# One tile of a depthwise convolution moved from TensorE to GpSimd, ScalarE and VectorE, with the step list set anew

## The chip, the cores and the metric

The kernel runs on all 8 cores of one Trainium2 chip. Each core takes 2 of the 16 images and works alone, with its own TensorE (PE), VectorE (DVE), ScalarE (ACT), GpSimd (POOL) and SyncE (SP, which here only issues copies). The metric is the device time in microseconds of the slowest core, and the median over several runs.

## What is computed

Two layers, one after the other, on x of 16 x 128 channels x 32 x 32:

```python
# Layer 0: self-attention over the 1024 positions, 8 heads of 16
qkv = xs @ W_proj + b_proj
w = softmax(einsum('bshd,bthd->bsth', q, k) * SCALE, axis=2)
x = einsum('bsth,bthd->bshd', w, v) @ W_out + b_out + xs
# Layer 1: linear attention on raw and convolved q, k, v
qkv = conv1x1(x, w_qkv)                        # 384 channels: three tiles of 128
agg = conv1x1(depthwise5x5(qkv, w_dw), w_pw)   # 25 taps per channel
q, k, v = relu(q), relu(k), [v; 1]             # of qkv and of agg
out = (v k^T) q, divided by its last row
x = x + conv1x1(out, w_proj)
```

The change is in `depthwise5x5`: each of its 384 channels is a sum of 25 shifted copies of the image, each times one weight.

## The kernel before

**Stages.** A front (to about 29 us) loads, projects the first queries and keys and finds the first row maxima. Then come 64 slots of attention. In each slot TensorE makes scores (L1177), ScalarE takes their exponential (L1278), and TensorE multiplies by the values (`weigh`, L1193). Beside the slots run 256 `mx` steps: TensorE computes scores in bf16 (L1154) and VectorE takes the maximum of 512 columns (L1462), which a later group of slots needs. After the last slot (about 276 us) comes what the list calls "Behind all attention".

**The second layer** is laid in between. When a chunk of an image has left attention (`wout`), TensorE makes its q, k and v tiles (`qkv`, tiles 0, 1 and 2 of 128 channels), ScalarE copies them into a padded image, and the depthwise convolution can begin on them. It is cut into pieces of rows: image 0 into two (448 and 576 columns), image 1 into three (448, 256 and 320 columns). A tile of a piece is worked in one of two ways:

- On TensorE: `STACKS` names the pieces and tiles for it. `load_conv` copies the padded image into a stack of four row shifts (16 copies on SP's queue, L831), and a `conv` unit (L1041) does 20 taps in 20 matmuls per part, four column groups side by side. VectorE evacuates it (L1398) and adds tap 20 in the same instruction. Taps 21 to 24 are steps `dve` or `pool`. The last stack (`BUILT`) is made by `lift` units instead of copies.
- Without TensorE: all 25 taps are steps `dve` or `pool`.

**A step `dve.b.c.t`** is one VectorE instruction on image b, piece c, tile t: accumulator = image x weight + accumulator, both inputs in SBUF (L1491; tap 0 without the sum, L1488). **A step `pool.b.c.t`** is a product on ScalarE (L1332) and, but for tap 0, an addition on GpSimd (L930). The taps of one tile form a chain, each on the accumulator that the one before wrote; GpSimd's products lie in a ring of three.

**The order** is written out by hand: `SCHEDULE` is one list of steps, and each engine does its own steps in the order of the list, waiting on semaphores. Steps of different engines that stand side by side in the list need not run together. `mx`, `weigh`, `scores` and the taps are numbered by their place; `qkv.1.4` is unit 4 of image 1 (tile 1, second chunk), `conv.1.8` is image 1, piece 1, tile 1, and `conv.1.10` tile 2 of that piece. The aggregated layer then takes the taps' sums: `aq` (tile 0), `anm` (tiles 1 and 2), `avk`, `aden`, `anum`, `adiv`, `proj`, `store`, and the same with r for the raw side.

**Queues that matter.** A `load_conv` waits until the conv units of the stack before have been read, then issues its 16 copies; `mx_rows` (L852) brings maxima into the query stack for a group of slots; both are SP's. `load_stack` (L779, L782) is SP's too.

Of the kernel before, what the change touches and what calls it, by code (L numbers as in the profile page):

```python
# [1518 lines left out]
```

## Time and profile before

| what | value |
|---|---|
| median of 3 runs | 340.46 us (339.23 to 340.85) |
| the profiled execution | 340.55 us |
| its span, first to last instruction, slowest core (core 0) | 338.8 us |
| spans of the 8 cores | 336.2 to 338.8 us |
| granted TensorE clock, mean of each core | 0.995 to 1.000 |
| busy: TensorE, VectorE, ScalarE, GpSimd | 95%, 85%, 71%, 47% of the span |

Times in the rows are microseconds from the span's first instruction, durations of one instruction are nanoseconds where a row says "mean". A row of the timeline merges neighbouring instructions of one engine and line (xN) and names the form of the first; in square brackets stands the idle time before it and what ended that. An engine that an instruction blocks while it is under way counts as busy.

### The profile page before, as it was taken

Reading aid. Unit: us, or ns where it says so; the run is one execution under the profiler, and the core shown is the slowest. Engines: PE = TensorE matmul, PEld = TensorE weight load, DVE = VectorE, ACT = ScalarE, POOL = GpSimd, SP = SyncE. Lnnn points to the kernel's source line nnn. Section 1 sums busy time; section 2 is a strip of 40 time slices with the busy share of each in tenths; the row PEclk is TensorE's granted clock in tenths of the full one; section 3 lists DMA queues with packets and bytes.
Section 4 is the critical chain, followed back from the end, with each engine's and each line's share of the span. In section 5 each row is a group of like instructions: output and inputs, shape, how many; then the busy total and the mean of one; then the engine's idle time right before and its main releaser. Section 6 shows DMA issues by size and latency. Waiting matters only on the chain.

```text
span 338.8 us, 6677 instructions; the slowest of 8 cores (336.2 to 338.8 us)
## 1 busy us (share of the span) xinstructions
PE 323.0 (95%) x2381; PEld 154.8 (46%) x2381; DVE 289.1 (85%) x516; ACT 239.6 (71%) x369; POOL 160.4 (47%) x146
## 2 busy tenths in 40 slices
...
GB/s 141 90 100 104 57 60 117 21 0 0 5 8 117 72 49 3 1 49 0 88 72 1 4 78 80 0 3 1 153 96 4 3 87 54 2 0 3 33 32 62
DMA packets 16615, 15.66 MB, mean 46 GB/s; under 512 B 6590, under 2 KB 13126, under 8 KB 16582
## 3 DMA queue, kind: packets, MB, share of 16 engines
...
q10 hardware_dynamic: 622, 0.10, 0.3%
q14 instruction: 14, 0.11, 0.1%
HBM read 1.76 MB, written 1.05 MB: 8 GB/s over the span
## 4 chain that ended last, share of the span: by engine, by line
PE 61%; DVE 25%; issue 4%; DMA 3%; SPq 3%; POOL 3%; ACT 1%; ACTq 0%; DVEq 0%; POOLq 0%
PE o_ps L1193 15%; PE st L1177 12%; DVE mx_half L1462 11%; PE mxs L1154 10%; DVE dw L1491 7%; PE misc L1041 6%; PE misc L1009 3%; POOL dw L930 3%; DMA bq<-in_L_conv_b_proj 2%; PE misc L1154 1%; PE misc L1003 1%; DMA q_stack<-dw 1%; SPq L782 1%; SPq L779 1%; PE mxs L1146 1%
## 5 line engine op out<-in xcount | busy, mean ns | idle before, releaser
L930 POOL TENSOR_TENSOR dw<-dw,dw_product 128x448 f32<-128x448 f32 (+3 forms) x102 | 121.4, 1203 | 95.7 <-ACT dw_product L1332 82.7
L1462 DVE TENSOR_REDUCE mx_half<-mxs 128x1 f32<-128x512 f32 x216 | 140.1, 680 | 20.2 <-PE mxs L1154 12.6
L1278 ACT ACTIVATE probs<-st 128x1024 f32<-128x1024 f32 x86 | 85.7, 1025 | 28.4 <-PE st L1177 27.3
L1154 PE MATMUL mxs<-k_stack,q_stack 96*128 96x512 bf16 x209 | 75.4, 383 | 5.1 <-DVE mx_half L1462 2.2
L1491 DVE SCALAR_TENSOR_TENSOR dw<-padded,w_dw_sb,dw 128x448 f32<-128x448 f32 (+3 forms) x98 | 76.2, 810 | 3.2 <-POOL dw L930 2.8
L1177 PE MATMUL st<-q_stack,k_stack 99*128 99x256 bf16 (+1 forms) x352 | 73.7, 321 | 0.3 <-ACT probs L1278 0.3
L1332 ACT ACTIVATE dw_product<-padded,w_dw_sb 128x448 f32<-128x448 f32 (+3 forms) x102 | 64.5, 662 | 5.1 <-POOL dw L930 4.8
L1154 PEld LDWEIGHTS mxs<-k_stack,q_stack 96*128 96x128 bf16 x209 | 19.4, 97 | 63.0 <-DVE mx_half L1462 44.2
L1193 PE MATMUL o_ps<-probs,v_sb 128*32 128x256 f32 (+1 forms) x480 | 45.8, 479 | 0.0
L1177 PEld LDWEIGHTS st<-q_stack,k_stack 99*128 99x128 bf16 x352 | 33.0, 98 | 25.7 <-issue 6.8
L1278 ACT ACTIVATE l_raw<-st 128x1024 f32<-128x1024 f32 x21 | 21.5, 1024 | 7.0 <-PE st L1177 6.2
L894 POOL TENSOR_TENSOR dw_product<-dw_product,dw 128x512 f32<-128x512 f32 x8 | 9.2, 1155 | 28.5 <-ACT dw_product L1213 28.5
L1041 PE MATMUL misc<-k_stack,conv_w 128*32 128x288 f32 (+2 forms) x360 | 22.2, 390 | 0.4 <-ACT q_raw L1225 0.3
L1278 ACT ACTIVATE q_agg<-st 128x1024 f32<-128x1024 f32 x21 | 21.6, 1026 | 0.8 <-PE st L1177 0.7
L918 POOL TENSOR_TENSOR conv_w<-own_channel,w_stack 128x1920 f32<-128x1920 f32 x1 | 3.4, 3422 | 37.4 <-DMA w_stack<-w_dw_sb 37.4
L1193 PEld LDWEIGHTS o_ps<-probs,v_sb 128*32 128x32 f32 x480 | 11.7, 108 | 16.9 <-issue 11.2
L1462 DVE TENSOR_REDUCE mx_half<-misc 128x1 f32<-128x512 f32 x27 | 18.4, 682 | 0.9 <-PE misc L1154 0.7
L1193 PE MATMUL o_ps<-l_raw,v_sb 128*32 128x256 f32 (+1 forms) x112 | 19.2, 496 | 0.0
L1193 PE MATMUL o_ps<-q_agg,v_sb 128*32 128x256 f32 (+1 forms) x112 | 19.0, 492 | 0.0
L1041 PEld LDWEIGHTS misc<-k_stack,conv_w 128*32 128x32 f32 x360 | 11.0, 108 | 10.8 <-issue 2.5
L1009 PE MATMUL misc<-x_all,w_qkv_t 128*128 128x512 f32 (+1 forms) x24 | 11.6, 562 | 0.4 <-DVE x_all L1405 0.4
L1154 PE MATMUL misc<-k_stack,q_stack 96*128 96x512 bf16 x27 | 10.3, 381 | 0.0
...
## 6 DMA issues: line engine op xcount, KB each, us to landing
...
q_stack<-mx_part SPq DMA_DIRECT2D x18, 2.0 KB
```

Source lines behind the costliest of these rows:

```text
L894: pool.tensor_tensor(left, left, parts[b][:, PARTS * t, half(i)], ALU.subtract).then_inc(rest_ready, 1)
L918: pool.tensor_tensor(conv_w[:, :, :], own_channel[:, :].unsqueeze(1).broadcast_to(shape), w.unsqueeze(2).broadcast_to(shape), ALU.mult).th ...
L930: pool.tensor_tensor(acc, acc, dw_product[:, adds % PRODUCTS, 0:n], ALU.add).then_inc(pool_adds, 1)
L1009: return pe.matmul(to[:, 0:CHUNKS[b][n][1]], w_qkv_t[:, t, :], y[:, chunk(b, n)], start=True, stop=True)
L1041: ins = pe.matmul(grid(to[32 * j:32 * j + 32, 0:rows * SIDE]), conv_w[:, (j * CT + t) * TAPS + dx, :], image[:, r * rows:r * rows + rows, ...
L1154: pe.matmul(banks[COUNT.bank[step]], q_stack[0:STACK, hf, h, queried], k_stack[0:STACK, b, h, half(kh)], start=True, stop=True).then_inc(m ...
L1177: ins = pe.matmul(to, k_stack[0:STACK + PARTS, b, quad * QUAD + h, tile(kt)], q_stack[:, hf, quad * QUAD + h, at], start=True, stop=True)
L1193: ins = pe.matmul(o_ps[32 * h:32 * h + 32, 0:width(g)], v_sb[:, b, kt, c0:c0 + 32], moving, start=(kt == 0), stop=(kt == KT - 1))
L1278: act.activation(probs_of(s, i), st[:, heads, :], ACT.Exp, scale=SCALE).then_inc(probs_ready, 1)
L1332: act.activation(grid(to), taps_of(b, c, t, tap), ACT.Copy, scale=w_dw_sb[:, t, tap:tap + 1]).then_inc(product_ready, 1)
L1462: dve.tensor_reduce(mx_half[:, g % 2, at, kh:kh + 1], banks[COUNT.bank[step]], AX.X, ALU.max).then_inc(mx_taken, 1)
L1491: ins = dve.scalar_tensor_tensor(out=acc, in0=taps_of(b, c, t, tap), scalar=w, in1=acc, op0=ALU.mult, op1=ALU.add)
```

## The change

`STACKS` loses tile 1 (the keys) of image 1's middle piece, so `conv.1.8` goes out of the list and `load_conv.3` copies one tile instead of two, still in 16 copies. The tile's 25 taps become steps: `dve.1.1.1` and `pool.1.1.1`, 25 in all where there were 4. The list is set anew from the first line to the last: 118 `dve` steps for 101, 110 `pool` steps for 106, 17 `warm` steps for 14, and 11 conv units for 12; all other steps are the same in number. Which of the taps of the other tiles are `dve` and which `pool` has changed too. No function is changed.

The start, slots 50 to 54, and the end of the list from slot 59 on:

```diff
-STACKS = [(0, 1, (1,)), (0, 1, (2,)), (1, 0, (1, 2)), (1, 1, (1, 2)), (1, 2, (1, 2))]
+STACKS = [(0, 1, (1,)), (0, 1, (2,)), (1, 0, (1, 2)), (1, 1, (2,)), (1, 2, (1, 2))]
...
 # Front.
-warm*8 load_x.0 warm kf.0.0 qf.0.0 k.0.0 mx*3 k.0.1 mx*3 load_bias kf.0.1 mx*3 fills.0 load_x.1 mx*2 q.0.0 mx*2
-load_stack.0.0.k mx warm mx*2 v.0.0 load_stack.0.0.0 mxT.0.0 v.0.1 q.0.1 warm mx warm mx*2 warm mx*2 mx_rows.0 warm
-mx*2
+warm*2 load_x.0 warm*2 load_bias warm*4 kf.0.0 qf.0.0 fills.0 k.0.0 mx*2 load_x.1 mx*2 k.0.1 mx*2 kf.0.1 warm*2 mx*5
+q.0.0 mx*5 warm*2 v.0.0 load_stack.0.0.k mxT.0.0 q.0.1 v.0.1 mx load_stack.0.0.0 mx warm*2 mx*2 mx_rows.0
+load_stack.0.1.k mx*2 warm*2
...
 # Slot 50.
-scores*2 mx den.1.1 weigh pool.0.1.1 dve.0.0.0 dve.0.0.1 pool.0.0.1 mx
+scores*2 den.1.1 mx weigh
 # Slot 51.
-scores pool.0.0.2 mx wout.1.0 scores dve.0.1.0 mx*2 qkv.1.0 dve.0.1.0 pool.0.0.2 weigh dve.0.1.0 pool.0.0.1 mx qkv.1.3
-mx dve.0.0.2
+scores pool.0.0.2 dve.0.0.0 pool.0.0.1 mx_rows.8 dve.0.1.1 mx wout.1.0 dve.0.1.0 pool.0.0.1 scores mx*2 dve.0.1.0
+qkv.1.0 dve.0.0.1 weigh pool.0.0.1 dve.0.0.2 pool.0.0.2 mx qkv.1.3 dve.1.0.0
 # Slot 52.
-scores qkv.1.6 scores dve.0.1.0 dve.0.0.2
+scores qkv.1.6 scores mx pool.0.1.0 mx weigh o_copy.7
 # Slot 53.
-scores mx*2 o_copy.7 weigh scores mx weigh pool.1.0.0 mx dve.0.0.1*2
+scores dve.1.0.0 dve.0.1.0 scores weigh
 # Slot 54.
-scores dve.0.0.2 scores mx_rows.8 pool.0.0.2 mx osum.1.2 mx dve.0.1.0 weigh load_conv.2 pool.0.0.2
+scores mx dve.0.0.2 scores mx weigh osum.1.2 dve.0.0.1 dve.0.0.2 mx pool.0.0.2 o_wide.7 pool.0.0.2
...
 # Slot 59.
-scores pool.0.1.2 den.1.3 pool.0.1.0 weigh wout.1.1 scores
+scores dve.1.0.0 pool.0.1.2 dve.0.0.2 scores conv.1.5
 # Slot 60.
-scores dve.1.0.0*2 conv.1.5 weigh qkv.1.4 dve.1.0.0 pool.0.0.2 scores dve.0.1.0
+scores dve.0.1.2 weigh load_conv.2 dve.1.0.0 qkv.1.4 scores pool.1.1.1 dve.0.0.1 pool.0.0.0 pool.0.1.0 pool.1.1.1
+weigh dve.1.0.0 o_copy.9 conv.1.3 dve.1.0.0
 # Slot 61.
-scores pool.1.0.0 dve.0.1.2 dve.0.0.2 conv.1.3 weigh dve.0.0.1 pool.0.0.0 dve.0.0.1 o_copy.9 qkv.1.7 scores pool.0.1.2
-pool.0.1.0
+scores qkv.1.7 dve.0.0.2 dve.0.0.1 pool.1.1.1 scores pool.1.1.1 pool.1.0.0
 # Slot 62.
-scores conv.1.2 dve.1.0.0 dve.1.1.0 weigh qkv.1.1 dve.1.0.1 scores conv.1.4 pool.1.0.0
+scores conv.1.2 dve.0.1.0 weigh qkv.1.1 dve.1.0.0 pool.1.1.0 dve.1.1.0 dve.1.0.0 scores pool.1.1.1 dve.1.0.1
 # Slot 63.
-scores dve.0.0.2 scores dve.1.0.0 o_wide.9 osum.1.4 dve.1.1.0 dve.1.0.0 weigh pool.1.0.0 o_copy.10 weigh dve.1.1.0
-dve.0.0.2 pool.1.1.0 weigh
+scores pool.1.1.1 conv.1.4 scores dve.1.0.0 pool.1.1.0 dve.0.0.2 osum.1.4 pool.1.0.1 dve.1.1.1 weigh dve.1.0.0
+pool.1.1.0 o_copy.10 weigh o_wide.9 weigh
 # Behind all attention.
-o_wide.10 mx_rows.10 pool.1.0.2 den.1.4 osum.1.5 dve.1.0.0 anm.0.3 den.1.5 pool.1.1.0*2 dve.1.0.1 wout.1.2 anm.0.1
-anm.0.2 clear qkv.1.2 load_conv.3 dve.1.0.0 anm.0.0 pool.1.2.0 dve.1.0.1 dve.1.0.0 lift.1.2 pool.1.2.0 dve.1.0.2
-dve.0.1.0*2 dve.1.1.0 lift.1.3 lift.1.7 pool.1.1.0 dve.1.2.0 lift.1.5 dve.1.1.0 pool.1.0.2 pool.1.0.0 conv.1.8
-dve.1.1.0 lift.1.6 dve.0.1.0 dve.1.0.0 pool.1.2.0 dve.1.1.1 dve.1.2.0*2 lift.1.1 pool.1.1.0*2 lift.1.4 dve.1.1.0
-conv.1.10 aq.0.1 pool.1.1.1 dve.1.0.0 pool.1.1.0 aq.0.0 qkv.1.8 pool.1.1.0 dve.1.2.0 pool.1.1.2 avk.0.0 dve.1.0.0
-qkv.1.5 dve.1.0.0 dve.1.1.2 dve.1.1.0 pool.1.1.0 pool.1.0.2 pool.1.2.0 conv.1.16 lift.1.0 aden.0.0 aden.0.1 dve.1.1.0
-l_wide.0.1 anum.0.0 dve.1.2.2 dve.1.2.0 adiv.0.0 dve.1.2.0 dve.1.1.0 anum.0.1 dve.1.2.0 dve.1.1.2 pool.1.2.0 dve.1.0.0
-dve.1.1.0 dve.1.0.1 store.0.1 adiv.0.1 rnm.1.0 pool.1.1.0 rnm.1.2 rnm.1.1 rnm.1.3 dve.1.2.0 store.0.0 store.1.0
-pool.1.2.0 dve.1.1.2 rvk.1.0 pool.1.1.0 dve.1.0.0 dve.1.1.0 pool.1.1.1*2 dve.1.0.0 proj.0.1 pool.1.1.0 rden.1.0
-pool.1.2.0 dve.1.1.0 pool.1.0.0 rden.1.1 pool.1.2.2 dve.1.2.0 store.1.2 pool.1.2.1 rnum.1.1 conv.1.14 l_wide.1.0
-pool.1.2.1 dve.1.2.0*2 rnum.1.0 rdiv.1.0 dve.1.2.1 aq.1.0 pool.1.2.1 dve.1.2.0 dve.1.2.2 dve.1.2.0 rdiv.1.1 pool.1.2.2
-dve.1.2.0 proj.0.0 anm.1.0 dve.1.2.0 anm.1.1 pool.1.2.0 anm.1.3 dve.1.2.0*2 anm.1.2 avk.1.0 aq.1.1 aden.1.0 anum.1.0
-aden.1.1 raw_half.1.0 l_wide.1.1 adiv.1.0 anum.1.1 proj.1.0 adiv.1.1 raw_half.1.2 raw_half.1.1 proj.1.2 proj.1.1
-store.1.1
+den.1.4 o_wide.10 pool.1.1.1 osum.1.5 anm.0.3 dve.1.0.2 dve.1.0.0 den.1.5 dve.1.0.0 pool.1.1.0*2 dve.1.1.1 anm.0.2
+wout.1.2 dve.1.1.1 dve.1.0.1 dve.1.1.1 qkv.1.2 pool.1.2.0 dve.1.0.0 dve.1.1.0 dve.1.0.0 anm.0.1 dve.0.1.0 dve.1.1.1
+clear lift.1.5 pool.1.1.0 dve.1.0.2 pool.1.1.0 dve.1.2.0 pool.1.1.0 lift.1.6 lift.1.2 dve.1.2.0 dve.0.1.0 pool.1.1.0
+anm.0.0 dve.1.1.1 lift.1.4 lift.1.7 conv.1.10 pool.0.1.0 dve.1.1.1 pool.1.1.0 pool.1.1.2 dve.1.2.0 lift.1.1 dve.1.2.0
+pool.1.1.1*2 avk.0.0 aq.0.0 dve.1.2.0 pool.1.1.0*2 pool.1.0.0 dve.1.2.0 dve.1.1.1 lift.1.3 dve.1.1.1 lift.1.0
+pool.1.1.2 pool.1.1.1 dve.1.0.0 qkv.1.8 dve.1.0.0 dve.1.0.2 dve.1.1.1 mx_rows.10 pool.1.1.0 load_conv.3 pool.1.1.0
+conv.1.16 aq.0.1 warm pool.1.0.2 pool.1.2.0 aden.0.0 aden.0.1 dve.1.1.1 pool.1.1.0 anum.0.1 dve.1.2.0 dve.1.2.2
+store.0.0 dve.1.0.0 pool.1.1.0 l_wide.0.1 dve.1.1.1 dve.1.1.0 dve.1.1.1 anum.0.0 dve.1.1.2 adiv.0.0 dve.1.1.0
+dve.1.1.1 dve.1.2.0 pool.1.1.1 dve.1.2.0 adiv.0.1 qkv.1.5 rnm.1.1 dve.1.1.0 rnm.1.0 rnm.1.3 dve.1.2.0 rnm.1.2
+store.0.1 pool.1.0.1 store.1.0 rvk.1.0 dve.1.2.0 proj.0.1 pool.1.1.0*2 dve.1.1.0 pool.1.0.0 dve.1.0.0 dve.1.2.0
+dve.1.1.0 rden.1.0 pool.1.2.0 rden.1.1 conv.1.14 dve.1.2.1 pool.1.0.0 l_wide.1.0 rnum.1.0 dve.1.1.2 dve.1.2.0
+dve.1.2.1 dve.1.2.0 store.1.2 pool.1.2.1 pool.1.2.0 aq.1.0 dve.1.2.2 pool.1.2.1 rdiv.1.0 dve.1.2.2 rnum.1.1 rdiv.1.1
+dve.1.2.0 anm.1.0 dve.1.2.0*2 proj.0.0 pool.1.2.2 dve.1.2.0 anm.1.1 dve.1.2.0*2 anm.1.2 dve.1.2.0 anm.1.3 avk.1.0
+aq.1.1 aden.1.0 anum.1.0 raw_half.1.0 aden.1.1 l_wide.1.1 adiv.1.0 anum.1.1 store.1.1 proj.1.0 adiv.1.1 raw_half.1.1
+raw_half.1.2 proj.1.2 proj.1.1
...
```

Between these, in the slots left out: `load_stack.1.0.k` goes from slot 5 to slot 9, `load_conv_w` from slot 9 to slot 13, `conv_w` from slot 14 to slot 13, and `mx_rows.7` from ahead of `load_conv.1` to behind it.

## Rows read from the trace of the kernel before

**Rows 1.** The page, totals: busy us, share of the span, instructions.
```profile
PE 323.0 (95%) x2381; PEld 154.8 (46%) x2381; DVE 289.1 (85%) x516; ACT 239.6 (71%) x369; POOL 160.4 (47%) x146
```

**Rows 2.** Windows: stretch, its length, PE, PEld, DVE, ACT, POOL busy; clock; DMA.
```profile
80.00:218.00 138.00, 137.45 (x867) 52.88 (x866) 122.73 (x217) 113.07 (x152) 62.33 (x49) 1.00 0.19 38
218.00:250.00 32.00, 30.18 (x258) 15.06 (x257) 30.86 (x50) 28.28 (x39) 15.61 (x12) 1.00 0.29 66
250.00:277.00 27.00, 26.39 (x363) 16.31 (x362) 19.74 (x33) 21.80 (x34) 14.78 (x11) 1.00 0.08 20
...
276.10:326.30 50.20, 49.05 (x434) 33.98 (x435) 48.08 (x83) 33.24 (x79) 35.30 (x35) 1.00 0.11 29
```

**Rows 3.** The chain that ended last: start, length, what (end of the span).
```profile
289.25 3.83 DVE dw L1491 x4
...
313.92 3.02 POOL dw L930 x3
...
319.43 2.09 DVE dw L1491 x3
...
321.65 1.05 POOL dw L930
...
322.84 1.13 PE misc L1059 x8
```

**Rows 4.** Timeline, 262 to 267 us: start, length, engine, line, operands.
```profile
262.67 0.69 DVE L1491 SCALAR_TENSOR_TENSOR dw<-padded,w_dw_sb,dw 128x448 f32<-128x448 f32 x1 [1.04 <-POOL dw L930]
263.27 0.44 DVE L1398 SCALAR_TENSOR_TENSOR dw<-padded,w_dw_sb,misc 128x224 f32<-128x224 f32 x1
263.42 2.62 POOL L930 TENSOR_TENSOR dw<-dw,dw_product 128x448 f32<-128x448 f32 x2 [0.79 <-DVE dw L1491]
263.63 2.90 DVE L1491 SCALAR_TENSOR_TENSOR dw<-padded,w_dw_sb,dw 128x448 f32<-128x448 f32 x2
```

**Rows 5.** Groups by form: busy us, mean ns (VectorE 120-160, GpSimd 100-160, ScalarE 250-326 us).
```profile
L1491 DVE SCALAR_TENSOR_TENSOR dw<-padded,w_dw_sb,dw 128x448 f32<-128x448 f32 x3 | 2.0, 675 | 0.0
...
L930 POOL TENSOR_TENSOR dw<-dw,dw_product 128x448 f32<-128x448 f32 x16 | 18.1, 1135 | 33.5 <-ACT dw_product L1332 33.2
...
L1332 ACT ACTIVATE dw_product<-padded,w_dw_sb 128x256 f32<-128x256 f32 x16 | 7.8, 514 | 1.2 <-POOL dw L930 1.2
```

**Rows 6.** Timeline around attention's end: conv.1.8, its evacuation, load_conv.3, the last weighs.
```profile
274.64 1.05 PE L1193 MATMUL o_ps<-probs,v_sb 128*32 128x256 f32 x16
...
284.84 2.37 PE L1041 MATMUL mxs<-k_stack,conv_w 128*32 128x256 f32 x40
...
287.96 0.47 DVE L1398 SCALAR_TENSOR_TENSOR dw<-padded,w_dw_sb,mxs 128x256 f32<-128x256 f32 x1
...
271.95 11.10 SPq L831 DMA_DIRECT2D k_stack<-padded  x16
```

**Rows 7.** Timeline: single taps and a single add with nothing beside them.
```profile
314.60 0.47 DVE L1491 SCALAR_TENSOR_TENSOR dw<-padded,w_dw_sb,dw 128x256 f32<-128x256 f32 x1
...
323.57 0.53 DVE L1491 SCALAR_TENSOR_TENSOR dw<-padded,w_dw_sb,dw 128x320 f32<-128x320 f32 x1
...
324.25 0.86 POOL L930 TENSOR_TENSOR dw<-dw,dw_product 128x320 f32<-128x320 f32 x1 [1.55 <-DVE dw L1491]
```

**Rows 8.** Timeline: load_conv.1 on SP, slot 48's first exponential, VectorE's wait in the front.
```profile
197.12 10.05 SPq L831 DMA_DIRECT2D k_stack<-padded  x16
...
217.84 1.02 ACT L1278 ACTIVATE probs<-st 128x1024 f32<-128x1024 f32 x1 [1.05 <-PE st L1177]
...
26.31 0.69 DVE L1462 TENSOR_REDUCE mx_half<-mxs 128x1 f32<-128x512 f32 x1 [2.05 <-PE mxs L1154]
```

**Rows 9.** Waits for L1462: us, times, longest (80-180, 180-218, 218-250 us).
```profile
PEld mxs L1154 <- DVE mx_half L1462: 20.1, 40, 0.8
...
PEld mxs L1154 <- DVE mx_half L1462: 4.2, 9, 0.8
...
PEld mxs L1154 <- DVE mx_half L1462: 3.4, 7, 0.8
```

More of the change, by code:

```diff
@@ L182 @@
 # Slot 0.
-scores mx*2 load_stack.0.1.k w_qkv.0.0 mx*2 scores
+scores mx*2 w_qkv.0.0 load_stack.0.1.0 mx scores mx
 # Slot 1.
-scores mx k.1.0 mx weigh mx load_stack.0.1.0 w_proj.0.0 mx scores mx v.1.0 mx*2
+scores mx k.1.0 mx*2 scores weigh w_proj.0.0 mx
 # Slot 2.
-scores mx mxT.0.1 scores mx
+scores mx scores mx v.1.0 mx*2
 # Slot 3.
-scores mx load_rest weigh scores mx*2 mx_rows.1 mx pw_full weigh mx k.1.1 mx*3 q.1.0 mx*2
+scores mx*2 mxT.0.1 weigh mx scores load_rest mx pw_full mx_rows.1 weigh mx k.1.1 mx*4 q.1.0 mx*2
@@ L198 @@
 # Slot 8.
-scores*2 mx*2
+scores*2 mx osum.0.1 mx
 # Slot 9.
-scores mx osum.0.1 mx_rows.2 mx_rows.3 mx scores mx*2 weigh load_conv_w padding mx o_wide.1 mx
+scores mx load_stack.1.0.k scores mx mx_rows.2 mx_rows.3 mx*2
 # Slot 10.
-scores*2 mx den.0.1 mx weigh mx*2
+scores weigh mx o_wide.1 scores mx den.0.1 mx weigh mx*2
 # Slot 11.
-scores*2 mx*2 weigh mx*3
+scores mx scores mx*2 weigh mx*2
 # Slot 12.
-scores*2 mx*2 weigh mx load_stack.1.0.0 mx*2
+scores*2 mx*3 weigh mx load_stack.1.1.k mx
@@ L208 @@
 # Slot 13.
-scores mx scores weigh load_stack.1.1.k mxT.0.3
+scores mx scores load_conv_w padding mx weigh mxT.0.3 conv_w mx
 # Slot 14.
-scores conv_w mx scores mx*2 weigh mx
+scores mx weigh mx scores mx*2
 # Slot 15.
-scores mx scores mx*2 w_pw.0.0
+scores mx*2 scores fills.1 mx
 # Slot 16.
-scores mx scores mx o_copy.2 mx weigh fills.1 mx*2 weigh mx
+scores load_stack.1.0.0 mx weigh scores mx o_copy.2 mx o_wide.2 weigh mx w_pw.0.0 mx
 # Slot 17.
-scores mx osum.0.2 mx o_wide.2 scores mx weigh mx den.0.2
+scores*2 osum.0.2 mx*2 weigh den.0.2
```

84 lines of the change are left out of this document (42 added, 42 removed).

## The prediction

> **What bounds the kernel now.** I read the views from the outside in. First the page's totals [rows 1]: TensorE 95% busy, VectorE 85%, ScalarE 71%, GpSimd 47%. This average hides two regimes, so the second view is the busy time by stage [rows 2]. In the middle of attention (80 to 218 us) VectorE works 122.73 of 138 us, so it is idle for 15.3 us, while TensorE shows no idle time worth the name. From 218 to 250 us VectorE has 30.86 of 32 us. From 250 to 277 us it is idle again (19.74 of 27). Behind attention (276.1 to 326.3 us, from the last attention evacuations to the last convolution tap) it is busy 48.08 of 50.20 us, and GpSimd 35.30.
>
> Third, the chain of waits that ended last [rows 3]. Behind attention it runs over convolution taps: VectorE's (L1491), then GpSimd's adds (L930), then both in turn, until 322.7 us. Only then does TensorE take it over, for about 16 us of aggregation, division, projection and store. TensorE's convolution (L1041) is not on it there, although TensorE is densely filled at that time.
>
> Fourth, why the two tap engines together look fuller than either. Around 263 us [rows 4] a VectorE tap on 448 columns alone takes 0.69 us. Just after it, two taps take 2.90 us while two GpSimd adds take 2.62 us: the four together occupy 263.42 to 266.53 us, 3.11 us, about what they need one after the other (two adds at 1.135, two taps at 0.675 [rows 5] make 3.62 us, less what overlaps at their starts). The VectorE instruction that reads PSUM beside one SBUF operand (L1398, the evacuation of a convolution unit) keeps its 0.44 us beside the same add. So a tap on VectorE and an add on GpSimd exclude each other, and to spread taps over the two engines buys little. A blocked instruction counts as busy, which is why both show high shares.
>
> The Trainium skill, page "SBUF — State Buffer", section "Who interferes with whom", says that a VectorE instruction with two SBUF inputs and a GpSimd instruction that reads SBUF hold a shared port pair in turn, the loser blocked for the whole instruction. The trace agrees, except that 3.11 us is less than 3.62 us: a blocked instruction has part of its start behind it. By the strict rule the tail's added work, below, would cost its full 5.6 us, by the rows 5.0 us.
>
> **What the change removes.** TensorE no longer computes the keys' tile (image 1, piece 1, tile 1): conv.1.8, 40 matmul records of 256 columns in 2.37 us, and its evacuation on VectorE, 0.47 us, which also did tap 20 [rows 6]. Conv.1.8 ran at 284.84 us, in the stretch in which VectorE and GpSimd carry the chain. I cost the removal on TensorE at zero; what hides it is VectorE's 48.08 of 50.20 us. load_conv.3 copies one tile instead of two, but its 16 issues stay, and these made its 11.10 us on SP's queue [rows 6]; zero as well. conv.1.10 still needs it, and its first issue waits for conv.1.4, now one slot later. TensorE has lifts to do meanwhile; if they don't last, anm, avk and aq behind conv.1.10 wait some 1 us (one matmul unit), not on the chain.
>
> **What it adds.** The tile now has 25 taps instead of 4: 21 more steps, 17 on VectorE and 4 on GpSimd (each of these with a product on ScalarE), since the other tiles are shared out anew. Counted by list from "Behind all attention" on:
>
> VectorE before: 14 taps of 256 columns, 20 of 320, 14 of 448, 3 of 576. After: 21, 26, 12, 2.
> GpSimd before: 15 adds of 256, 12 of 320, 5 of 448. After: 22, 6, 5 and one of 576.
>
> Prices of one alone: taps 0.47 (256), 0.53 (320), 0.675 (448); adds 0.86 (320), 1.135 (448) [rows 5, 7]. From these by slope, as estimates: tap 0.81 (576), adds 0.72 (256) and 1.41 (576). Taps before 6.58 + 10.60 + 9.45 + 2.43 = 29.06 us, after 9.87 + 13.78 + 8.10 + 1.62 = 33.37 us. Adds before 10.80 + 10.32 + 5.68 = 26.80 us, after 15.84 + 5.16 + 5.68 + 1.41 = 28.09 us. In sum 55.86 us before, 61.46 us after, 5.60 us more. Before did its 55.86 us in 50.20 us, a factor of 0.90, so I take 5.03 us. From this comes the evacuation, 0.47 us, as VectorE itself is nearly full: +4.6 us. Lower bound: the new order also fills VectorE's 2.12 idle us, +2.4 us. Upper bound: nothing overlaps and the evacuation was free, +5.6 us. I stay at 4.6 since the tail itself is the nearest row.
>
> ScalarE gets two more products there (35 for 33, about 0.51 us each [rows 5]) with 33.24 of 50.20 us busy [rows 2]; zero.
>
> **What moves.** Ahead of "Behind all attention" VectorE gets 8 taps of 448 more and one of 256 less (57 for 50), 8 x 0.675 - 0.47 = 4.9 us; GpSimd's adds there change from 49, 20 and 1 (448, 576, 256) to 46, 19 and 7, which is -3.41 - 1.41 + 4.32 = -0.5 us. Queued behind those taps on VectorE are the reductions (L1462) that free the banks for the mx matmuls. I cost them at zero, because VectorE's idle 15.3 us (80 to 218) and 7.3 us (250 to 277) can take them, and since the full stretch of 218 to 250 us holds as many as before: none for two in slots 50 and 52, but seven for four in slot 51 and three for two in slot 54. Without that cover it is 4.4 us. A gain is possible: TensorE is idle for 1.82 us in 218 to 250 and 0.61 us in 250 to 277 us, in sum 2.4 us; so -2.4 to +4.4, value 0.
>
> SP's queue: load_stack.1.0.k goes behind load_stack.0.0.1, load_conv_w behind load_stack.1.1.k, mx_rows.7 behind load_conv.1. The last puts 16 issues, 10.05 us from 197.12 us on, ahead of rows that slot 48 needs, whose exponentials begin at 217.84 us [rows 8]; some 8 us are left even after the three issues of mx_rows.7. Zero. GpSimd's queue gets padding and conv_w closer together, long before slot 40 needs them. In the front the first scores come one reduction earlier (22 for 23, 0.68 us) and two warm matmuls later (0.38 us each); a third one behind attention costs as little. What VectorE waits for there, 2.05 us, ends with the copy into q_stack [rows 8], whose place is unchanged: 0, within 0.8 us either way.
>
> **Sum.** Against the profiled execution, 340.55 us (span 338.8 us and 1.75 us around it; the median of the runs is 340.46 us, 0.1 us off): 340.55 + 4.6 = 345.1 us. What is late next is the same alternation of taps and adds, only longer; the final 16 us of TensorE and VectorE in turn shift by as much.
>
> **The rivals.**
> A. The cover in attention is gone too: the 4.4 us of the moved taps delay the reductions, TensorE waits, and attention ends later. For it: VectorE is full from 218 to 250 us. Against it: the idle time on both sides. 345.1 + 4.4 = 349.5 us.
> B. A draw: attention ends 2.4 us earlier and the tail takes only its lower bound. 340.55 + 2.4 - 2.4 = 340.5 us. For it: everything was ordered anew. Against it: both bounds must hold at once.
> C. Faster, by one mechanism: the new order takes away TensorE's waits for VectorE's reductions in attention. The loader's waits at L1154 for L1462 sum to 20.1, 4.2 and 3.4 us in 80 to 180, 180 to 218 and 218 to 250 us [rows 9], 27.7 us in all, though most lie beside matmuls that still run. If a quarter is real and goes, that is 6.9 us: 345.1 - 6.9 = 338.2 us. It decides from 6.3 us on (the tail's 4.6 and 1.7 us for half a per cent). Against it: VectorE has 4.9 us more work among these reductions, not less.
> That the change doesn't do what it says can be left out: the list gives the tile all 25 taps, and no conv.1.8.
>
> **How the numbers follow.** Forecast 0.47, A 0.15, B 0.20, C 0.15, and 0.03 for something slower that I have not thought of. The forecast's own range is 340.55 + 2.4 - 0.8 to 340.55 + 5.6 + 0.8, 342.1 to 347.0 us. To hold 8 in 10 the range reaches over B to the upper half of C and the lower half of A: 338.5 to 349.0 us. Half a per cent, 1.7 us, is about what a measurement of this kernel can tell from no change. Faster by more is C with a little of B, 0.16; within it is most of B and the edge of the forecast, 0.21; slower is most of the forecast, A and the unnamed, 0.63.
>
> **What would show it.** The tail step: from the last attention evacuation to the last tap 54 to 56 us instead of 50.2 us, VectorE and GpSimd exchanging the chain as now, no TensorE convolution on it. A blocked tap's excess: the mean of taps next to adds stays well over the alone prices. The zero in attention: the last weigh matmuls of attention end near 275.7 us as now [rows 6]; if it comes over 2 us later, A; over 4 us earlier, C. The removal's zero would be wrong if the part behind attention were no longer than before although it holds 5.6 us more of taps and adds: then TensorE, or the order, had bound it, and my reading of the chain was wrong.

## Result and the profile after

The changed kernel took 349.57 us (median of four runs), the kernel before 339.85 us beside it: ratio 1.0268 [1.0215, 1.032], slower. Some executions of any kernel here are slow, with some cores at a lower clock; of these four 355.21 us is one, the others took 347.96 to 349.81 us, and the ratios leave such runs out. The forecast was 345.1 us with a range up to 349.0 us: the direction holds, the forecast loss is about half of the measured one, and the time lies 0.6 us above the range.

The granted clock is where the two kernels differ at first sight. The list of cores (span, mean granted TensorE clock), three of the changed kernel's eight in the profiled execution:

```profile
core 0: 347.6 us, clock 0.984
...
core 2: 348.3 us, clock 0.985
...
core 5: 345.7 us, clock 0.989
```

Core 7 of this execution had half its clock for 20 us in the front and is left out. Before, all cores but one stood at 0.999 or more. I read core 5, and core 3 of the kernel before (span 337.0 us, tail as in [rows 2]). A straight line through the span and clock of all other core records of the four runs (31, with clocks of 0.984 to 0.995) gives, carried on to clock 1.00, 343.4 us, and 2.5 us more for each per cent lost; the kernel before has 337.2 us at 1.00. By this estimate about 6 us of the loss is the new order itself, and in the slowest cores' 347 to 348 us about 4 us more is lost clock. The prediction's +4.6 us stands against the 6 us; the 4 us had no term.

By landmarks (the first exponential, then the first exponentials of slots 8, 16, ..., the end of the last weigh, the last tap, the end of the span), in us:

| | front | 0-8 | 8-16 | 16-24 | 24-32 | 32-40 | 40-48 | 48-56 | 56 to last weigh | tail | end |
|---|---|---|---|---|---|---|---|---|---|---|---|
| before, core 3 | 28.2 | 39.2 | 22.3 | 31.6 | 23.8 | 32.6 | 38.4 | 29.0 | 28.9 | 50.6 | 12.5 |
| after, core 5 | 26.9 | 41.3 | 21.9 | 33.9 | 24.1 | 34.4 | 38.7 | 27.6 | 28.9 | 55.2 | 12.7 |
| after, core 2 | 27.2 | 42.9 | 21.9 | 35.3 | 24.1 | 34.4 | 39.8 | 27.6 | 28.9 | 53.7 | 12.5 |

On core 5 the attention part is 3.8 us longer (front -1.3, slots 0 to 16 +1.7, 16 to 24 +2.3, 24 on +1.1), the tail 4.6 us. Core 2, the slowest but core 7, divides otherwise: 8.1 us in attention and 3.1 us in the tail. It has half the clock for 3.4 us each at 46.6, 114.9 and 186.6 us, core 5 at 38.0 and 317.9 us. The four cores whose clock does not fall in the tail (0, 2, 3, 7) all have a tail of 53.7 us. So on the slowest cores most of the loss lies ahead of the tail, where the forecast had zero. The windows that answer to [rows 2] (same columns; the fourth is the tail; the last is a stretch in it):

```profile
80.00:221.00 141.00, 137.72 (x864) 52.18 (x863) 127.52 (x221) 110.69 (x147) 58.08 (x45) 1.00 0.17 38
221.00:253.00 32.00, 30.68 (x271) 15.53 (x272) 28.34 (x50) 29.27 (x41) 19.15 (x14) 1.00 0.29 66
253.00:279.00 26.00, 25.02 (x348) 14.63 (x338) 21.98 (x31) 23.21 (x38) 17.28 (x15) 1.00 0.04 11
...
277.80:333.00 55.20, 50.48 (x399) 33.69 (x399) 51.98 (x93) 34.19 (x81) 37.60 (x37) 0.97 0.05 14
...
317.90:321.30 3.40, 3.40 (x32) 1.49 (x28) 2.98 (x8) 0.93 (x2) 1.99 (x2) 0.50 0.00 0
```

In 80 to 221 us TensorE now idles 3.3 us, where it idled 0.55 us in 138 us. In the tail VectorE is nearly as full as before (3.2 us idle, before 2.1), but TensorE, dense before (1.2 us idle), stands idle for 4.7 us, and for 3.4 us it has half the clock (0.50, its lower level of 1.2 GHz). The chain of waits answers to [rows 3]:

```profile
294.00 1.93 POOL dw L931 x2
296.07 1.67 POOL dw L931 x2
...
300.78 2.18 POOL dw L931 x2
303.98 1.32 POOL dw L931
305.74 0.61 ACT k_nm L1313
306.49 1.15 PE st L1092 x8
...
317.67 4.52 PE mxs L1042 x40
```

Up to 305 us taps and adds carry it, as forecast. From 306.5 us to the end it is TensorE, the convolution of the last piece (L1042) included, and this is not as forecast: that convolution takes 4.52 us instead of the 2.86 us of cores 0 and 2, because the half clock falls on it. On those two cores the chain passes to TensorE at the same place and stays there too. What holds TensorE up at that place stands in the timeline: it waits 1.65 us for ScalarE's copy into k_nm (a step l_wide).

```profile
304.92 0.55 DVE L1423 RECIPROCAL l_rden<-l_den 128x64 f32<-128x64 f32 x1
305.32 0.52 ACT L1333 ACTIVATE dw_product<-padded,w_dw_sb 128x256 f32<-128x256 f32 x1 [0.28 <-POOL dw L931]
305.74 1.13 ACT L1313 COPY k_nm<-l_rden 128x512 f32<-128x512 f32 x2
306.49 1.15 PE L1092 MATMUL st<-ident,k_nm 128*128 128x128 f32 x8 [1.65 <-ACT k_nm L1313]
```

The copy needs the reciprocal, which comes late out of VectorE's queue of taps (it ends at 305.47 us), and it stands in ScalarE's queue behind a product that waits for GpSimd's add until 305.32 us. Which of the two holds it longer is not separated. So TensorE has the chain from there on, but gets it late through taps and adds.

The taps behind attention, answering to [rows 5, 7] (groups by form; VectorE's busy us and mean ns):

```profile
L1492 DVE SCALAR_TENSOR_TENSOR dw<-padded,w_dw_sb,dw 128x320 f32<-128x320 f32 x26 | 19.0, 745 | 0.4
L1492 DVE SCALAR_TENSOR_TENSOR dw<-padded,w_dw_sb,dw 128x256 f32<-128x256 f32 x21 | 12.9, 630 | 0.0
L1492 DVE SCALAR_TENSOR_TENSOR dw<-padded,w_dw_sb,dw 128x448 f32<-128x448 f32 x12 | 9.4, 797 | 0.0
```

Their counts are those of the prediction (26, 21, 12), and each shape lies above its price alone (530, 470, 675 ns).

In slots 16 to 24 one tap stands out in the timeline of core 5:

```profile
105.98 3.42 POOL L919 TENSOR_TENSOR conv_w<-own_channel,w_stack 128x1920 f32<-128x1920 f32 x1 [42.47 <-DMA w_stack<-w_dw_sb]
...
106.28 3.37 DVE L1489 TENSOR_SCALAR dw<-padded,w_dw_sb 128x448 f32<-128x448 f32 x1 [0.31 <-ACT q_raw L1226]
...
109.57 1.87 DVE L1463 TENSOR_REDUCE mx_half<-mxs 128x1 f32<-128x512 f32 x3
...
110.30 0.39 PE L1155 MATMUL mxs<-k_stack,q_stack 96*128 96x512 bf16 x1 [2.18 <-DVE mx_half L1463]
```

The first VectorE tap of the first tile takes 3.37 us instead of some 0.45 us, beside GpSimd's build of the convolution weights, which now waits for the DMA of w_stack until 105.98 us. The reductions behind the tap come late, and TensorE waits 2.18 us for them.

### The profile page after: what moved, and what is told of

It reads as the page before. It is cut to its first block, busy times and chain, and to the rows that moved or that the text cites. A ratio compares the mean times of both kernels' runs of the same rounds, so it can differ in the third digit from the quotient of the medians.

```text
span 353.4 us, 6633 instructions; the slowest of 8 cores (345.2 to 353.4 us)
## 1 busy us (share of the span) xinstructions
PE 333.2 (94%) x2344; PEld 156.5 (44%) x2344; DVE 298.5 (84%) x532; ACT 240.7 (68%) x373; POOL 164.0 (46%) x150
## 4 chain that ended last, share of the span: by engine, by line
PE 43%; DVE 13%; POOL 6%; issue 4%; ACT 1%; POOLq 0%; DVEq 0%
PE o_ps L1194 9%; PE st L1178 7%; PE mxs L1155 7%; POOL dw L931 6%; DVE dw L1492 5%; PE misc L1042 3%; DVE mx_half L1463 3%; PE misc L1010 2%; PE misc L1155 1%; PE st L1067 1%; DVE dw L1489 1%; PE misc L1025 1%; DVE mx_part L1367 1%; PE mxs L1042 1%; PE misc L991 1%
## 5 line engine op out<-in xcount | busy, mean ns | idle before, releaser
L931 POOL TENSOR_TENSOR dw<-dw,dw_product 128x448 f32<-128x448 f32 (+3 forms) x106 | 125.0, 1193 | 91.9 <-ACT dw_product L1333 69.8
L1463 DVE TENSOR_REDUCE mx_half<-mxs 128x1 f32<-128x512 f32 x215 | 138.6, 679 | 24.1 <-PE mxs L1155 11.9
L1492 DVE SCALAR_TENSOR_TENSOR dw<-padded,w_dw_sb,dw 128x448 f32<-128x448 f32 (+3 forms) x114 | 84.1, 771 | 5.3 <-POOL dw L931 4.7
L1155 PE MATMUL mxs<-k_stack,q_stack 96*128 96x512 bf16 x208 | 73.7, 385 | 6.8 <-DVE mx_half L1463 5.2
L1333 ACT ACTIVATE dw_product<-padded,w_dw_sb 128x448 f32<-128x448 f32 (+3 forms) x106 | 65.5, 646 | 11.5 <-POOL dw L931 10.9
L1042 PE MATMUL misc<-k_stack,conv_w 128*32 128x288 f32 (+1 forms) x320 | 20.3, 399 | 0.0
L1463 DVE TENSOR_REDUCE mx_half<-misc 128x1 f32<-128x512 f32 x28 | 19.1, 682 | 1.0 <-PE misc L1155 0.8
L1042 PEld LDWEIGHTS misc<-k_stack,conv_w 128*32 128x32 f32 x320 | 10.1, 112 | 9.5 <-issue 1.9
L1147 PE MATMUL mxs<-probs 16*128 16x512 f32 x14 | 10.8, 969 | 1.9 <-ACT probs L1218 1.9
```

The source lines that it names most:

```text
L931: pool.tensor_tensor(acc, acc, dw_product[:, adds % PRODUCTS, 0:n], ALU.add).then_inc(pool_adds, 1)
L1042: ins = pe.matmul(grid(to[32 * j:32 * j + 32, 0:rows * SIDE]), conv_w[:, (j * CT + t) * TAPS + dx, :], image[:, r * rows:r * rows + rows, ...
L1147: pe.matmul(banks[COUNT.bank[step]], qf[rows, tile(qt)], kf[rows, half(kh)], start=True, stop=True).then_inc(mx_full, 1)
L1155: pe.matmul(banks[COUNT.bank[step]], q_stack[0:STACK, hf, h, queried], k_stack[0:STACK, b, h, half(kh)], start=True, stop=True).then_inc(m ...
L1333: act.activation(grid(to), taps_of(b, c, t, tap), ACT.Copy, scale=w_dw_sb[:, t, tap:tap + 1]).then_inc(product_ready, 1)
L1463: dve.tensor_reduce(mx_half[:, g % 2, at, kh:kh + 1], banks[COUNT.bank[step]], AX.X, ALU.max).then_inc(mx_taken, 1)
```

## Experiments

Theory 1: besides the longer tail, the loss is made ahead of slot 24, by the weights' late load and by stalls of TensorE after which its clock falls. Rivals: the moved taps cost it all over attention; or the tile's work alone does.

**The weights' load back in its place.** In the changed kernel:

```diff
 # Slot 9.
-scores mx load_stack.1.0.k scores mx mx_rows.2 mx_rows.3 mx*2
+scores mx load_stack.1.0.k scores mx mx_rows.2 mx_rows.3 load_conv_w mx*2
 # Slot 13.
-scores mx scores load_conv_w padding mx weigh mxT.0.3 conv_w mx
+scores mx scores padding mx weigh mxT.0.3 conv_w mx
```

> The changed kernel with one step of the copy queue put back: the copies of the convolution weights (load_conv_w) directly behind mx_rows.3 again, ahead of load_stack.1.1.k. Theory 1 (a collision of its own in attention): in the changed kernel the weights land some 4 us later, so GpSimd's spreading of them (3.42 us) falls on the first VectorE tap, which took 3.37 us there instead of about 0.45, and 12 reductions queue behind it. With the copies early the tap takes about 0.45 us, slot 20 of attention 2.3 us instead of 3.95, and the time falls by 1.7 to 2.2 us, and by about 1.5 more where a low-clock stretch followed that stall: from about 349.3 to 345.8 to 347.6 us. Theory 2 (the whole loss is the added taps): no change, 349 us.

Slots 16 to 24 are back at 31.7 us on all cores. The timeline of core 4 shows why, with the build 3.6 us earlier and the first tap clear of it:

```profile
102.41 3.42 POOL L919 TENSOR_TENSOR conv_w<-own_channel,w_stack 128x1920 f32<-128x1920 f32 x1 [37.45 <-DMA w_stack<-w_dw_sb]
...
107.76 0.45 DVE L1489 TENSOR_SCALAR dw<-padded,w_dw_sb 128x448 f32<-128x448 f32 x1 [0.32 <-ACT q_raw L1226]
```

So the collision and its 2.2 us are shown. The kernel's time did not follow: 351.57 us, ratio 1.0354 [1.0284, 1.0423]. On every core of the profiled execution the granted clock went to 0.81 at 311 to 314 us and stayed there to the end, but for 3.4 us at a half on five of them, and the end took 15.6 to 15.8 instead of 12.7 us. The one core record of this kernel at clock 1.00 has a span of 341.0 us, 2.4 us below the changed kernel's 343.4 at 1.00.

**The tile back on TensorE in the changed order.**

```diff
-STACKS = [(0, 1, (1,)), (0, 1, (2,)), (1, 0, (1, 2)), (1, 1, (2,)), (1, 2, (1, 2))]
+STACKS = [(0, 1, (1,)), (0, 1, (2,)), (1, 0, (1, 2)), (1, 1, (1, 2)), (1, 2, (1, 2))]
...
-anm.0.0 dve.1.1.1 lift.1.4 lift.1.7 conv.1.10 ...
+anm.0.0 lift.1.4 lift.1.7 conv.1.8 conv.1.10 ...
```

(The first 21 dve.1.1.1 and pool.1.1.1 go with it.)

> The changed kernel's order with its tile back on TensorE: conv.1.8 stands ahead of conv.1.10, the first 21 of the tile's 25 tap steps are gone, all else is as in the changed kernel. Theory 1 (taps and adds exclude each other, and they bound the part behind attention): there go 10 taps (0.39 us apart) and 4 adds (0.59 us each) from it, 6.3 us, and the evacuation of 0.47 us comes: 5.8 us less, 50 us instead of 55 from the last attention step to the last tap, and the 6 steps ahead of it give up to 3 us more: 341 to 344 us. What stays above the kernel before (about 340) is then the order's, in attention. Theory 2 (TensorE bounded that part before, and the loss comes from the order): no gain or a loss of up to 2.4 us, 349 to 352 us.

351.42 us, 1.0334 [1.0305, 1.0363]. Attention is as long as in the changed kernel, and the tail of core 4 is 53.7 us with full clock, though VectorE is busy for 45.63 us of it only:

```profile
278.10:331.80 53.70, 50.92 (x439) 34.17 (x439) 45.63 (x83) 31.67 (x77) 31.39 (x33) 1.00 0.10 28
```

Here the chain runs over TensorE almost throughout. In this order the tail is 53.7 us at full clock with the tile on TensorE and without it. So what the order costs and what the tile's taps cost there can't be told apart by this run: the order made for one share of the work is a poor frame to put the tile back into.

**The tile off TensorE in the order before,** 21 taps put between the others on VectorE:

```diff
-scores conv.1.2 dve.1.0.0 dve.1.1.0 weigh qkv.1.1 dve.1.0.1 scores conv.1.4 pool.1.0.0
+scores conv.1.2 dve.1.0.0 dve.1.1.1 dve.1.1.0 dve.1.1.1 weigh qkv.1.1 dve.1.0.1 dve.1.1.1 scores conv.1.4 pool.1.0.0
```

> The order of the kernel before with nothing but the tile taken from TensorE: conv.1.8 gone, 21 VectorE tap steps of the tile put in behind the VectorE taps from slot 62 on, nothing on GpSimd or ScalarE added. Theory 1: 21 taps 0.39 us apart less the evacuation of 0.47 us, all behind the last slots: +7.7 us, 347 to 349 us; attention unchanged (its last weigh near 275.7 us). Theory 2 (the new order, not the taps, makes the loss): under 343 us.

350.38 us in the lowest of four runs (the others 357.68 to 357.89 us). Attention stays as before up to slot 56; the tail of core 1 is 60.7 us, 10.1 us more. 17 of the 21 taps run behind the last weigh, 17 x 0.47 = 8.0 us at their price alone. The clock falls to half twice there (at 277.6 and 294.6 us, 6.8 us each), so the taps' part is not separated.

**One tile more on TensorE, in the order before** (the queries' of the same piece, 21 taps fewer):

```diff
-STACKS = [(0, 1, (1,)), (0, 1, (2,)), (1, 0, (1, 2)), (1, 1, (1, 2)), (1, 2, (1, 2))]
+STACKS = [(0, 1, (1,)), (0, 1, (2,)), (1, 0, (1, 2)), (1, 1, (0, 1, 2)), (1, 2, (1, 2))]
...
-conv.1.10 aq.0.1 ...
+conv.1.10 conv.1.6 aq.0.1 ...
```

> The other way round: the kernel before with one tile more on TensorE. The queries' tile of the same piece (image 1, piece 1, tile 0) is convolved by a unit conv.1.6 behind conv.1.10, load_conv.3 copies three tiles, and the first 21 of this tile's tap steps (11 on VectorE, 10 on GpSimd with ScalarE) are gone. Theory 1: 11 x 0.39 + 10 x 0.59 = 10.2 us of taps and adds less, of which 1.8 us in slots 62 and 63, against one evacuation of 0.47 us: 5 to 8 us less if TensorE, which gets 2.4 us more in a dense stretch, does not take over: 332 to 336 us, the fastest of all. Theory 2 (TensorE is as much the bound there): 340 to 343 us.

341.93 us, 1.0047 [1.0027, 1.0067]. The tail grows by 1.8 us although VectorE has 5.7 us less to do: TensorE fills it (core 4).

```profile
273.90:326.30 52.40, 51.44 (x479) 35.17 (x476) 42.37 (x76) 29.24 (x69) 26.09 (x25) 1.00 0.15 37
```

**Half the order each.** At the end of slot 16 both kernels have done the same steps, but for two warm matmuls and o_wide.2, so the orders can be crossed there. First the old front and slots 0 to 16 with the rest of the changed kernel:

```diff
-warm*2 load_x.0 warm*2 load_bias warm*4 kf.0.0 ...
+warm*8 load_x.0 warm kf.0.0 ...
...
 # Slot 17.
```

> The changed kernel with the front and slots 0 to 16 as they stood before; from slot 17 on everything is the changed order, the tile off TensorE included. Theory 1 (about half of the loss is made ahead of slot 24, by load_conv_w's late place and by TensorE stalls after which the granted clock falls; the other half is the longer tail): slots 0 to 8 take 39.2 us, 16 to 24 take 31.6 us as before, the clock keeps 1.00 until slot 40 at least, the tail from the last weigh to the last tap stays 54.5 to 55.5 us; the median is 344 to 346 us. Theory 2 (the loss in attention comes with the taps that were moved ahead of the tail, slots 32 to 64): the gain ahead of slot 24 is lost again behind it, attention ends near 277 us as in the changed kernel, median 348 to 350 us.

The slots came out as theory 1 said (39.2 and 31.5 us), and 24 to the last weigh takes, on the cores without a fall of the clock there, 153.8 us against 152.7 before: the changed order there, with its moved taps, costs 1.1 us. But the median is 349.55 us, 1.0291 [1.0269, 1.0313], and there theory 1 missed by 3.6 us. Cores 0, 1 and 5 have spans of 342.4 to 342.7 us; the others, up to 347.6 us, lost more clock, most of it in the tail. Windows of core 6:

```profile
300.00:311.00 11.00, 8.96 (x49) 7.13 (x50) 10.90 (x21) 8.25 (x20) 6.65 (x8) 1.00 0.00 1
311.00:317.00 6.00, 5.90 (x36) 3.94 (x38) 5.96 (x11) 2.88 (x6) 4.65 (x5) 0.81 0.01 3
317.00:321.00 4.00, 4.00 (x36) 1.33 (x28) 2.28 (x7) 1.23 (x2) 2.07 (x2) 0.55 0.00 0
321.00:331.00 10.00, 10.00 (x49) 6.75 (x46) 9.50 (x17) 4.86 (x12) 4.10 (x4) 0.81 0.05 15
```

TensorE stands idle for 2.04 of 11 us; then the clock is at 0.81, for 3.4 us at a half, and at 0.81 to the end.

Then the same with seven warm matmuls in that stretch:

```diff
-conv.1.16 aq.0.1 warm pool.1.0.2 pool.1.2.0 aden.0.0 aden.0.1 dve.1.1.1 ...
+conv.1.16 aq.0.1 warm*2 pool.1.0.2 pool.1.2.0 aden.0.0 warm*2 aden.0.1 warm*2 dve.1.1.1 ...
...
-... dve.1.1.1 anum.0.0 dve.1.1.2 adiv.0.0 ...
+... dve.1.1.1 anum.0.0 warm*2 dve.1.1.2 adiv.0.0 ...
```

> The kernel above with seven more warm matmuls (0.38 us each) behind attention, at aden.0.0, aden.0.1 and anum.0.0, where TensorE of the changed kernel is idle for 0.73 and 1.65 us and its clock falls to half at 302 to 318 us. They compute nothing. Theory 1 (the falls follow from TensorE standing idle): no fall between 300 and 322 us, the tail 0.5 to 1.5 us shorter than without the warm matmuls, 343 to 345 us. Theory 2 (the falls have nothing to do with TensorE's idle time): the same falls, and the 2.7 us of work either hides behind the taps (no difference) or lengthens the tail by up to 2.7 us, 344 to 348 us.

351.19 us, 1.0366 [1.0234, 1.0499]: no gain. The falls at 301 to 304 us (two cores without the warm matmuls) did not occur, those at 315 us and the 0.81 did. It gave the picture at full clock, though. Its core 3 kept it to the end:

```profile
core 3: 340.8 us, clock 1.000
```
```profile
274.50:328.20 53.70, 50.35 (x410) 33.50 (x406) 51.82 (x93) 34.17 (x81) 37.63 (x37) 1.00 0.05 15
```

With the front's loss and the clock's out of the way the change still costs 340.8 - 337.0 = 3.8 us, 3.1 us of it in the tail (53.7 for 50.6).

The other half, the changed order up to slot 16 and the rest as before:

```diff
-warm*8 load_x.0 warm kf.0.0 ...
+warm*2 load_x.0 warm*2 load_bias warm*4 kf.0.0 ...
...
 # Slot 17.
```

> The other half: the front and slots 0 to 16 in the changed order, from slot 17 on everything as before, the tile on TensorE. Theory 1: slots 0 to 8 take 41 us with a stretch at half the granted clock near 38 to 50 us on most cores, while the front is 1.3 us shorter; slots 16 to 24 take 32 to 35 us, depending on whether the weights' product meets a first tap here; the tail stays 50.6 us; 340.5 to 344 us. Theory 2 (the front's order costs nothing): 339.2 to 340.5 us, clock 1.00.

347.52 us, 1.0222 [1.0197, 1.0247], more than either theory said. Slots 16 to 24 take 32.8 to 33.0 us on five cores (+1.3), and 36.6 to 37.9 us on the three whose clock falls at 112 to 114 us: the fall costs 3.7 to 5 us on top of the wait. (Here the late build delays GpSimd's first add, and a VectorE tap waits for that.) The tail is 50.6 us, the end 12.5 us, as before. By their times the halves do not add up, 2.2% and 2.9% against 2.7% for the whole: the slowest core sets the time, and each core loses clock at other places. At full clock the halves do add up. Cores 2 and 5 of this run, at clock 1.000, have spans of 339.1 and 338.6 us, 1.6 to 2.1 us above 337.0; with the 3.8 us of the other half that makes 5.4 to 5.9 us, beside the 6 us of the straight line.

**The removal alone,** in the order before; 21 of the tile's 25 taps are left out:

```diff
-STACKS = [(0, 1, (1,)), (0, 1, (2,)), (1, 0, (1, 2)), (1, 1, (1, 2)), (1, 2, (1, 2))]
+STACKS = [(0, 1, (1,)), (0, 1, (2,)), (1, 0, (1, 2)), (1, 1, (2,)), (1, 2, (1, 2))]
...
-dve.0.1.0*2 ... pool.1.0.2 pool.1.0.0 conv.1.8
+dve.0.1.0*2 ... pool.1.0.2 pool.1.0.0
...
-                plan.append(("tap_" + name, b, c, t, following(numbers, PE_TAPS + 1 if on_pe else 0)))
+                plan.append(("tap_" + name, b, c, t, following(numbers, PE_TAPS + 1 if on_pe or numbers == (1, 1, 1) else 0)))
```

> The order before with conv.1.8 gone from TensorE and nothing in its place: 21 of the tile's 25 taps are left out, and the tap that follows starts the tile. It prices what the removal gives by itself. Theory 1 (the taps and adds bound the tail, as predicted: TensorE's 2.37 us are worth nothing, only VectorE's 0.47 us of evacuation goes): tail 50.1 us, 339.4 us. Theory 2 (TensorE is a second bound that lies beside the taps within a microsecond, so both together decide): tail 48.5 to 49.8 us, 338 to 339.2 us. Theory 3 (TensorE alone bounds it): tail 48.2 us or less, 337.5 us.

340.61 us, 1.0032 [0.9994, 1.0069]: TensorE's 2.37 us are worth nothing, as predicted. On seven cores of the profiled execution the tail is 51.8 us, 1.2 us longer than before; on the eighth, at clock 1.00, 50.4 us. What became of the removed work, core 4:

```profile
288.71 3.25 PE L1050 MATMUL st<-dw,w_pw_t 128*128 128x512 f32 x4 [1.98 <-DVE dw L1491]
```
```profile
285.00:289.00 4.00, 2.02 (x33) 1.06 (x26) 3.96 (x5) 1.46 (x4) 4.00 (x4) 1.00 0.00 0
289.00:292.00 3.00, 3.00 (x5) 1.24 (x4) 2.96 (x6) 1.40 (x3) 1.70 (x3) 0.54 0.00 0
```

It is a wait of 1.98 us for a tap, and the clock falls to half right behind it. With six warm matmuls in its place:

```diff
-dve.0.1.0*2 ... pool.1.0.2 pool.1.0.0 dve.1.1.0
+dve.0.1.0*2 ... pool.1.0.2 pool.1.0.0 warm*6 dve.1.1.0
```

> The removal alone once more (21 of the tile's taps left out), with six warm matmuls (0.38 us each, 2.3 us) where conv.1.8 stood. In the run without them TensorE waits there for 1.98 us for a tap (L1491), and the clock falls to half for 3.4 us at 289 us on 7 of 8 cores; their tail is 51.8 us, that of the core without the fall 50.4 us. Theory 1 (TensorE's idle time is what the clock falls after): no fall at 289 us on any core, tail 50.4 us on all, 339.5 to 340.2 us. Theory 2 (the fall does not come from the idle time): falls at 289 us as without the warm matmuls, tail 51.8 us, 340.6 us.

No fall at 289 us on any core, tail 50.4 us on all eight, median 340.85 us, ratio 1.0001 [0.9967, 1.0036]. The same window, core 4:

```profile
289.00:292.00 3.00, 3.00 (x19) 2.23 (x18) 2.96 (x7) 2.44 (x6) 2.00 (x2) 1.00 0.02 5
```

One edit that computes nothing but fills the idle time takes the fall away on seven of seven cores, and with it the 1.4 us: there the idle time is its cause.

**Both tiles' 21 taps left out,** to see what lies under the taps (as the removal alone, and the queries' tile the same way):

```diff
-... following(numbers, PE_TAPS + 1 if on_pe or numbers == (1, 1, 1) else 0)))
+... following(numbers, PE_TAPS + 1 if on_pe or numbers in ((1, 1, 0), (1, 1, 1)) else 0)))
```

> The removal alone, and of the queries' tile of the same piece 21 taps left out too: behind attention 8 taps and 10 adds of 256 columns fewer (8 x 0.47 and 10 x 0.72 us alone, 11.0 us; by the factor 0.90 9.9 us), and 2.4 us less on TensorE. Theory 1 (taps and adds bound the tail, TensorE is a second bound close under it): the tail goes from 50.4 us to 46 to 48.5 us, where TensorE or its waits take over, 335.5 to 338.5 us. Theory 2 (the written order, not the amount of taps and adds, sets the tail's length): 49.5 to 51 us, 339 to 341 us. Theory 3 (the taps are the only bound): about 41 us, 331 us.

337.19 us, 0.9926 [0.99, 0.9952]; tail 48.1 us on all cores. With 18 taps and adds fewer, which take 11.0 us alone, it falls by 2.3 us from the 50.4 us of the run before; then TensorE has it:

```profile
274.00:322.20 48.20, 47.24 (x400) 32.87 (x397) 42.31 (x74) 28.64 (x68) 25.48 (x24) 1.00 0.07 22
```

**GpSimd's adds without their reads:** it writes zeros to the product buffer instead.

```diff
-pool.tensor_tensor(acc, acc, dw_product[:, adds % PRODUCTS, 0:n], ALU.add).then_inc(pool_adds, 1)
+pool.memset(dw_product[:, adds % PRODUCTS, 0:n], 0.0).then_inc(pool_adds, 1)
```

> The order before; GpSimd writes zeros to the product buffer (no SBUF input) where it adds the product to the tile, so its adds are left out; their place in the order and every wait stay. Theory 1 (a tap and an add exclude each other because of GpSimd's SBUF reads): the taps of 448 columns, 0.884 us in the mean before, come down to 0.67 to 0.72 us, the 51 taps behind attention from 38.5 us to 29 to 32 us in sum, GpSimd's steps get shorter, and the tail is bound by TensorE, 48 to 50 us. Theory 2 (GpSimd's writes are enough to block a tap): the 448 taps stay above 0.80 us.

346.81 us in its single run; core 5, at clock 1.00, has a span of 333.7 us. The taps behind attention, before (core 3) and here (core 5), groups by form:

```profile
L1491 DVE SCALAR_TENSOR_TENSOR dw<-padded,w_dw_sb,dw 128x448 f32<-128x448 f32 x14 | 12.9, 940 | 0.0
L1491 DVE SCALAR_TENSOR_TENSOR dw<-padded,w_dw_sb,dw 128x256 f32<-128x256 f32 x14 | 8.5, 611 | 0.0
```
```profile
L1491 DVE SCALAR_TENSOR_TENSOR dw<-padded,w_dw_sb,dw 128x448 f32<-128x448 f32 x15 | 9.9, 675 | 0.0
L1491 DVE SCALAR_TENSOR_TENSOR dw<-padded,w_dw_sb,dw 128x256 f32<-128x256 f32 x14 | 6.4, 465 | 0.0
```

The 51 taps sum to 29.25 us (38.53 before); the prediction's sum of prices alone was 29.06 us. 26 of them ran beside a write of zeros and took no longer than the rest. Still the tail is 49.4 us, and the chain lies on TensorE.

## Why the prediction was right, and where not

**Taps and adds exclude each other: right.** Without GpSimd's reads the taps fall to their prices alone (675 and 465 ns for 675 and 470). The Trainium skill, page "SBUF — State Buffer", section "Who interferes with whom", has it that a GpSimd instruction which only writes SBUF does not hold up a VectorE instruction with two SBUF inputs; the run agrees.

**The removal's zero: right, but under a thin cover.** It gives nothing (340.61 us), since the taps alone keep the tail at 50.4 us. But TensorE's bound lies close by. An estimate from the run with both tiles left out is 48.1 us and 2.4 us for conv.1.8, 50.5 us; one from the run with a unit more is 52.4 less 2.4 us, 50.0 us. So the two bounds meet within half a microsecond, which the chain of waits, with taps and adds alone on it until 322.7 us, did not show. And TensorE's free time is not free: seven of eight cores lost their clock after it.

**The tail, +4.6 us: mis-sized.** With full clock it is +3.1 us, within the bounds of 2.4 to 5.6. At least one of the counted taps and adds was running for 47.3 us before and 50.4 us after (union of their records, core 3 of the kernel before and of the run with the seven warm matmuls): +3.1 us for 5.60 us of work, where I took the factor 0.90 (5.03 us); VectorE's other work fell by 0.85 us (14.62 to 13.77) instead of 0.47. The step "the same alternation of taps and adds, only longer" with "no TensorE convolution on it" failed for the second half: there TensorE, late by its waits for taps and adds, has the chain to the end. So falls of its clock lengthen the tail: 53.7 us without one, 54.7 us with one at 304 to 306 us (cores 1 and 4), 55.2 us with one at 318 us (cores 5 and 6). That the cores with such a fall meet the forecast of 54 to 56 us is luck. How much of the 3.1 us is the tile's and how much the order's is not shown.

**The zero in attention: failed.** The sign that the prediction set for rival A, a last weigh over 2 us later than 275.7 us, came: 277.8 to 282.1 us on seven cores. But the mechanism was not A's, as the next three points tell.

**The zero for SP's moves: failed.** The prediction said "GpSimd's queue gets padding and conv_w closer together, long before slot 40 needs them", and did not ask what runs on VectorE beside conv_w. It met the first tap: 2.0 to 2.6 us (slots 16 to 24 on the cores without a fall of the clock there, against the kernel before and the run with the load in its place), and 3.7 to 4.0 us where the clock fell as well (cores 0, 2 and 3).

**The front, 0 within 0.8 us: holds in the net alone.** It is -1.3 us to the first exponential and +1.7 us given back in slots 0 to 16, net +0.4 us on core 5. **The moved taps, 0 (-2.4 to +4.4): nearly right,** +1.1 us from slot 24 on at full clock. So rival A's 349.5 us is met by the number, not by its mechanism.

**The clock: not in the sum.** About 4 us of the slowest cores, by the straight line. That TensorE's idle time brings half the clock is shown at one place (conv.1.8's, 1.98 us idle). For the stretches at 38 to 50 and at 111 to 115 us in the changed kernel it is argued: shortly ahead of them TensorE had idled for 1.1 to 1.7 us and for 1.8 to 2.2 us at a stretch, and the fall at 111 us was gone once the collision was (the run with the load in its place). Ahead of the falls at 186, 304 to 306 and 318 us the longest idle stretch is only 0.4 to 0.7 us, so their cause is open. In the run with the old front the warm matmuls took away the falls at 301 to 304 us on the two cores that had them, but not those at 315 us. What brings 0.81 is open too.

No version that does all the work beat the kernel before: a tile more on TensorE (341.93 us) and a tile less (at best 3.8 us slower) both lose, which fits two bounds that lie together.
